# Local softmax of a gated cross-attention kernel: maxima added on VectorE, one exponential per head parity, queries scaled on GpSimd

## What was changed

The queries are multiplied by their inverse norms on GpSimd, in a new stage between the Newton step and their transpose. The negative maxima then go to an SBUF tile, VectorE adds them to the scores in PSUM, and one exponential without scale or bias covers the four heads of a half. The causal mask, an identity times a mask in bf16 that opens each bank of scores, is written in four 64x64 quarters instead of two 128x128 products. The wait of the Newton step for the exponentials falls away. `TURN` and `BANK` are new throughout, for the cross attention too.

```diff
@@ TensorE
             def q_transposed(j):
-                pe.wait_ge(A["adq"], j + 1)
+                pe.wait_ge(A["scq"], j + 1)
@@ score_product
-                for e in range(2):
-                    of_heads.append(bank[take("s", 2 * j + e)])
-                    nc.tensor.matmul(of_heads[e][:, 0:256].rearrange("p (c k) -> p c k", c=4), identb[:, :],
-                                     causal[:, None, :].to_broadcast([P, 4, SEQ]),
+                for to, e in ((0, 0), (1, 1), (0, 1), (1, 0)):
+                    if len(of_heads) == e:
+                        of_heads.append(bank[take("s", 2 * j + e)])
+                    r, q = slice(64 * e, 64 * e + 64), slice(64 * to, 64 * to + 64)
+                    nc.tensor.matmul(of_heads[e][q, 0:256].rearrange("p (c k) -> p c k", c=4), identb[r, r],
+                                     causal[r, None, :].to_broadcast([SEQ, 4, SEQ]),
                                      start=True, stop=False, skip_group_check=True)
@@ ScalarE, exps_f
-                for c in range(4):
-                    n = 2 * c + e
-                    last = act.activation(Pf[:, j % 2, c, e, :], bank[BANK["s"][i]][:, c * SEQ:(c + 1) * SEQ], ACT.Exp,
-                                          bias=fb[:, j % 2, n:n + 1], scale=rn[:, j % 2, n:n + 1])
-                last.then_inc(E[e], 1)
+                sv = bank[BANK["s"][i]][:, 0:256].rearrange("p (c k) -> p c k", c=4)
+                act.activation(Pf[:, j % 2, :, e, :], sv, ACT.Exp).then_inc(E[e], 1)
@@ VectorE, newton
+                wait(dve, A["nw"], 2 * j)
...
                 wait(dve, A["sc"], j - 1)
-                wait(dve, E[0], j - 1)
-                wait(dve, E[1], j - 1)
+                wait(dve, A["scq"], j - 1)
@@ VectorE, maxima_f
-                fm = bank[BANK["s"][i]][:, 256:260]
-                dve.tensor_reduce(fm, sv, AX.X, ALU.max, negate=True).then_inc(MA[e], 1)
+                dve.tensor_reduce(fm[:, j % 2, e, :], sv, AX.X, ALU.max, negate=True).then_inc(MA[e], 1)
                 dve.wait_ge(MA[e], j + 1)
-                dve.tensor_tensor(fb[:, j % 2, e:8:2], fm, rn[:, j % 2, e:8:2], ALU.mult).then_inc(BI[e], 1)
+                dve.tensor_tensor(sv, sv, fm[:, j % 2, e, :, None].to_broadcast([P, 4, SEQ]), ALU.add).then_inc(BI[e], 1)
@@ GpSimd
+            def queries_scaled(j):
+                pool.wait_ge(A["nw"], 2 * j + 2)
+                pool.wait_ge(A["adq"], j + 1)
+                q = qr[:, j % 2, 0, :, :]
+                pool.tensor_tensor(q, q, rn[:, j % 2, 0:8, None].to_broadcast([P, FH, DH]),
+                                   ALU.mult).then_inc(A["scq"], 1)
@@ TURN (a few of its lines), BANK is new in the same way
-    "keys_scaled": [1193, 1320, 1482, 1583, 2022, 2104, 2205, 2289],
-    "q_transposed": [1264, 1420, 1511, 1624, 2033, 2106, 2210, 2279],
+    "keys_scaled": [1236, 1396, 1503, 1610, 2021, 2100, 2171, 2266],
+    "queries_scaled": [1253, 1369, 1487, 1593, 2005, 2137, 2154, 2250],
+    "q_transposed": [1276, 1410, 1531, 1619, 2031, 2156, 2172, 2271],
```

More of the change, by code:

```diff
@@ L46 @@
     "row_stats": [213],
-    "wv_high": [234, 443],
+    "wv_high": [234, 266],
     "qk_product": [None, None, 238, 246],
[L49 to L54, removed]
@@ L55 @@
-    "queries": [None, None, None, None, 291, 320, 391, 404, 538, 549, 561, 581, 644, 823, 834, 863],
-    "layer_tables": [292],
[L57 to L96, removed]
@@ L97 @@
-    "norms_inverse": [1124, 1294, 1454, 1555, 2002, 2063, 2177, 2269],
-    "q_rotated": [1152, 1376, 1459, 1600, 1973, 2082, 2174, 2227],
-    "newton": [1156, 1306, 1475, 1571, 2015, 2097, 2192, 2282],
-    "keys_scaled": [1193, 1320, 1482, 1583, 2022, 2104, 2205, 2289],
-    "q_transposed": [1264, 1420, 1511, 1624, 2033, 2106, 2210, 2279],
-    "k_transposed": [1272, 1412, 1502, 1601, 2040, 2123, 2223, 2307],
-    "qT_out": [1277, 1441, 1525, 1637, 2046, 2145, 2248, 2292],
-    "value_product": [1280, 1435, 1519, 1558, 1971, 1982, 2095, 2175],
@@ L105 @@
[L105 to L138, removed]
@@ L139 @@
-    "gated_third": [1840, 1977, 2568, 2649],
-    "down": [1849, 1860, 1999, 2010, 2577, 2589, 2658, 2669],
-    "mlp_residual": [1866, 1877, 2020, 2055, 2642, 2655, 2675, 2686],
+    "wv_low": [246, 441],
+    "qk_high": [None, None, 251, 259],
+    "scores": [257, 274, 300, 388, 414, 433, 507, 564, 630, 673, 690, 840, 943, 969, 1063, 1087],
+    "qk_low": [None, None, 262, 273],
+    "maxima": [284, 296, 389, 410, 438, 455, 540, 606, 686, 698, 712, 918, 997, 1029, 1085, 1122],
+    "cross_values": [291, 354, 405, 461, 471, 555, 621, 749, 857, 911, 987, 1021, 1104, 1123, 1190, 1234],
@@ new lines @@
+    "layer_tables": [292],
+    "exps": [296, 344, 408, 434, 461, 549, 584, 637, 699, 731, 824, 970, 1019, 1046, 1097, 1155],
+    "cross_values_out": [307, 370, 490, 517, 527, 676, 743, 881, 928, 968, 1052, 1096, 1132, 1155, 1251, 1266],
+    "queries": [None, None, None, None, 319, 331, 342, 363, 524, 543, 591, 610, 707, 726, 737, 798],
+    "bias_gated": [324],
+    "reciprocals": [325, 420, 501, 537, 539, 578, 696, 742, 753, 760, 879, 1007, 1050, 1095, 1169, 1195],
+    "row_rstd": [330],
+    "queries_out": [None, None, None, None, 336, 371, 379, 387, 541, 576, 616, 628, 790, 798, 806, 815],
@@ new lines @@
+    "probs_normalised": [343, 424, 505, 541, 568, 628, 700, 746, 762, 813, 909, 1011, 1054, 1117, 1203, 1219],
+    "normalised": [None, None, 345, 380],
+    "probs_transposed": [376, 454, 536, 583, 602, 718, 783, 791, 867, 876, 962, 1080, 1114, 1162, 1227, 1291],
+    "keys_transposed": [None, None, 384, 450],
+    "keysT_out": [None, None, 395, 488],
+    "probsT_out": [399, 480, 550, 596, 666, 731, 796, 806, 904, 938, 1039, 1106, 1175, 1185, 1241, 1320],
+    "keysT_low": [None, None, 465, 502],
@@ new lines @@
+    "cross_mixed": [487, 496, 653, 662, 763, 772, 891, 900, 1001, 1010, 1142, 1151, 1206, 1215, 1330, 1357],
+    "weights_high": [521, 558, 584, 645, 900, 1071, 1360, 1722],
+    "add_bias": [594, 622, 806, 1154],
+    "weights_low": [601, 657, 717, 779, 1096, 1161, 1768, 1935],
+    "cross_mixed_out": [611, 624, 666, 725, 776, 785, 961, 966, 1015, 1150, 1194, 1207, 1220, 1229, 1352, 1370],
+    "cross_out": [810, 1030, 1243, 1379],
+    "cross_added": [846, 1068, 1281, 1417],
+    "x1_rstds": [864, 1087, 1300, 1436],
@@ new lines @@
+    "x1_normalised": [875, 1117, 1316, 1454],
+    "shifted": [887, 1138, 1326, 1460, 1849, 1857, 1984, 2091],
+    "hT_high": [896, 1147, 1336, 1470, 1859, 1868, 1994, 2102],
+    "hT_low": [915, 1165, 1343, 1476, 1864, 1879, 2012, 2114],
+    "k_product": [921, 1170, 1342, 1481, 1866, 1924, 2001, 2111],
+    "q_product": [932, 1179, 1368, 1498, 1875, 1934, 2020, 2133],
+    "k_squares": [939, 1186, 1359, 1499, 1882, 1986, 2027, 2143],
+    "k_rotary": [949, 1207, 1369, 1520, 1893, 2016, 2056, 2158],
@@ new lines @@
+    "q_squares": [950, 1199, 1384, 1514, 1893, 1968, 2047, 2177],
+    "causal": [958],
+    "q_rotary": [978, 1297, 1398, 1549, 1956, 1978, 2095, 2206],
+    "q_summed": [1009, 1226, 1433, 1539, 1912, 2035, 2075, 2196],
+    "k_summed": [1019, 1197, 1388, 1510, 1922, 2002, 2045, 2186],
+    "norms_clipped": [1049, 1239, 1452, 1568, 1934, 2055, 2089, 2225],
+    "norms_inverse": [1073, 1243, 1455, 1572, 1976, 2073, 2092, 2228],
+    "q_rotated": [1134, 1319, 1464, 1571, 1977, 2059, 2117, 2227],
@@ new lines @@
+    "newton": [1170, 1261, 1471, 1584, 1997, 2090, 2118, 2241],
+    "k_rotated": [1182, 1339, 1412, 1542, 1914, 2038, 2079, 2197],
+    "keys_scaled": [1236, 1396, 1503, 1610, 2021, 2100, 2171, 2266],
+    "queries_scaled": [1253, 1369, 1487, 1593, 2005, 2137, 2154, 2250],
+    "q_transposed": [1276, 1410, 1531, 1619, 2031, 2156, 2172, 2271],
+    "k_transposed": [1283, 1417, 1524, 1628, 2052, 2144, 2215, 2295],
+    "qT_out": [1288, 1423, 1551, 1632, 2055, 2169, 2217, 2288],
+    "kT_out": [1297, 1431, 1543, 1641, 2065, 2194, 2238, 2310],
@@ new lines @@
+    "value_product": [1298, 1425, 1471, 1593, 1970, 1991, 2122, 2223],
+    "score_product": [1313, 1439, 1567, 1644, 2098, 2183, 2245, 2319],
+    "maxima_f": [1330, 1347, 1458, 1479, 1589, 1612, 1665, 1678, 2123, 2136, 2226, 2246, 2268, 2290, 2334, 2347],
+    "values_out": [1339, 1486, 1530, 1610, 1997, 2035, 2185, 2296],
+    "exps_f": [1347, 1375, 1481, 1494, 1605, 1628, 1684, 1693, 2138, 2151, 2247, 2261, 2283, 2305, 2357, 2367],
+    "values_placed": [1350, 1497, 1541, 1621, 2008, 2046, 2196, 2307],
@@ new lines @@
+    "exps_summed": [1360, 1443, 1492, 1501, 1625, 1638, 1691, 1700, 2149, 2177, 2259, 2281, 2306, 2315, 2365, 2378],
+    "probs_normalised_f": [1386, 1455, 1520, 1530, 1637, 1649, 1703, 1712, 2187, 2218, 2283, 2293, 2318, 2328, 2377, 2389],
+    "probs_transposed_f": [1468, 1492, 1541, 1545, 1663, 1669, 1723, 1727, 2232, 2238, 2304, 2308, 2341, 2345, 2405, 2409],
+    "probsT_out_f": [1477, 1507, 1560, 1564, 1674, 1679, 1734, 1738, 2251, 2256, 2318, 2323, 2353, 2362, 2416, 2420],
```

(27 more changed lines are left out.)

## The program it belongs to

```python
q = l2norm(q) * qs
k = l2norm(k) * ksc
q, k = rotary_xpos(q, k)
# local_attention, q times 8:
sim = jnp.einsum('bhwid,bhwjd->bhwij', bq, bk)
sim = jnp.where(mask, -jnp.finfo(sim.dtype).max, sim)
attn = jax.nn.softmax(sim, axis=-1)
out = jnp.einsum('bhwij,bhwjd->bhwid', attn, bv)
```

## Baseline

| | |
|---|---|
| median of 3 runs | 165.16 us (165.11 to 165.63) |
| profiled execution | 167.46 us, span of its slowest core 165.6 us |
| PE (TensorE matmul) | 150.6 us busy, 91% |
| DVE (VectorE) | 121.5 us, 73% |
| ACT (ScalarE) | 119.3 us, 72% |
| POOL (GpSimd) | 93.0 us, 56% |

### Profiler output for the unedited kernel

How to read it: one execution, slowest core, us unless ns; L and a number is a source line. 1 busy time by engine, 2 the same in 40 slices (tenths; PEclk the granted TensorE clock), 3 DMA queues, 4 the chain that set the end, 5 groups by cost and what they waited for, 6 DMA issues and landing times. The chain is left out here.

```text
span 165.6 us, 4795 instructions; the slowest of 8 cores (162.6 to 165.6 us)
## 1 busy us (share of the span) xinstructions
PE 150.6 (91%) x1722; PEld 124.4 (75%) x1722; DVE 121.5 (73%) x353; ACT 119.3 (72%) x373; POOL 93.0 (56%) x117
## 2 busy tenths in 40 slices
PE   7769999999999999999999998799999977899773
PEld 2257999998989888979687766697977655588562
DVE  0468658786466669899999896667989998775651
ACT  5136497895494734972697999885879999985971
POOL 1214705829958227498747988514457788456600
PEclk9987999999999999999999999999999999999999
DMA  3889285000000240000010100200001110100002
GB/s 104 177 248 293 49 319 173 2 4 0 4 0 0 59 198 0 4 4 4 2 32 4 32 4 8 61 0 4 2 0 36 32 32 4 34 4 0 2 4 63
DMA packets 10637, 8.28 MB, mean 50 GB/s; under 512 B 4811, under 2 KB 9206, under 8 KB 10614
## 3 DMA queue, kind: packets, MB, share of 16 engines
q1 hardware_dynamic: 10468, 7.91, 16.7%
q10 hardware_dynamic: 146, 0.07, 0.2%
HBM read 6.66 MB, written 0.26 MB: 42 GB/s over the span
## 5 line engine op out<-in xcount | busy, mean ns | idle before, releaser
L881 ACT ACTIVATE Pr<-bank,mx 128x128 f32<-128x128 f32 x64 | 22.7, 379 | 7.2 <-DVE mx L1071 7.0
L1384 POOL TENSOR_TENSOR qr<-rab 128x512 f32<-128x512 f32 x16 | 20.5, 1284 | 11.7 <-DVE rab L1123 11.7
L1368 POOL TENSOR_TENSOR Pr<-Pr,rc 128x512 f32<-128x512 f32 x16 | 16.6, 1039 | 15.3 <-DVE rc L1076 15.3
L965 ACT ACTIVATE Pf<-bank,fb,rn 128x64 f32<-128x64 f32 x64 | 20.7, 420 | 0.2
L1123 DVE TENSOR_TENSOR rab<-bank,RT 128x1024 f32<-128x1024 f32 x16 | 19.2, 1218 | 1.4 <-ACT sq L944 1.3
L567 PE MATMUL bank<-KT,QP 128*128 128x128 f32 x128 | 17.0, 277 | 0.0
L567 PEld LDWEIGHTS bank<-KT,QP 128*128 128x128 f32 x128 | 15.7, 192 | 0.5
L1378 POOL TENSOR_TENSOR Pf<-Pf,fr 128x256 f32<-128x256 f32 x16 | 9.8, 614 | 9.2 <-DVE fr L1187 9.1
L1071 DVE TENSOR_REDUCE mx<-bank 128x4 f32<-128x512 f32 x16 | 10.9, 682 | 5.3 <-PE bank L573 5.3
L881 ACT ACTIVATION_READ_ACCUMULATOR Pr<-bank,mx 128x1 f32 x64 | 14.0, 218 | 0.0
L870 ACT ACTIVATE QP<-bank 128x512 f32<-128x512 f32 x16 | 9.7, 615 | 4.6 <-PE bank L539 4.2
(11 more groups left out here) (144 smaller groups left out, 467.1 us busy)
## 6 DMA issues: line engine op xcount, KB each, us to landing
W<-in_wqkv SPq DMA_DIRECT2D x2, 768.0 KB, 4.8
VX<-V SPq DMA_DIRECT2D x16, 64.0 KB, 2.1
W<-in_w SPq DMA_DIRECT2D x2, 341.0 KB, 5.3
pack<-in_pack SPq DMA_DIRECT2D x1, 552.0 KB, 9.3
Wv<-in_wv SPq DMA_DIRECT2D x2, 256.0 KB, 6.2
Wout<-in_wout SPq DMA_DIRECT2D x1, 512.0 KB, 8.2
Wo<-in_wo SPq DMA_DIRECT2D x2, 256.0 KB
XC<-in_ctx SPq DMA_DIRECT2D x2, 128.0 KB, 3.4
```

The costliest lines, as they stand in the source:

```text
L881: last = act.activation(Pr[:, u4, i, :], sv[:, i, :], ACT.Exp, bias=mx[:, u4, i:i + 1], accum_out=sm[:, u4, i:i + 1])
L965: last = act.activation(Pf[:, j % 2, c, e, :], bank[BANK["s"][i]][:, c * SEQ:(c + 1) * SEQ], ACT.Exp, bias=fb[:, j % 2, n:n + 1], scale=rn ...
L1368: pool.tensor_tensor(Pr[:, n % 4, :, :], Pr[:, n % 4, :, :], rc[:, n % 4, :, None].to_broadcast([P, 4, KEYS]), ALU.mult).then_inc(s_pn, 1)
L1384: return pool.tensor_tensor(qr[:, j % 2, w, :, :].rearrange("p h (s d) -> p h s d", s=2), cos, sin, ALU.add)
```

## Forecast, written ahead of the run

The prediction took ScalarE's queue to set the second layer's pace, with VectorE taking over after the change. Gains of 1.3 us there and 0.4 us in the first layer made 1.7 us, hence 163.5 us, range 161.6 to 165.4 us.

## Measured

The edit cost 0.99% of the run time.

The changed kernel took 167.84 us (167.49 to 168.14, 4 runs), the kernel before 165.39 us in the same rounds; the ratio is 1.0099 with a 95% interval of 1.0050 to 1.0148. It is slower by 1.0%, where 163.5 us was forecast.

A forecast was written before the change was run, and what follows sets the result against it.

The forecast's parts named there:

- The sizes: Local attention, both layers: one exponential 394 ns, addition 421 ns, scaling of queries 1042 ns, mask in quarters counted as nothing.
- the 14.4 us: ScalarE, local attention: one exponential replaces four, 0.9 us less for each of 16 halves.
- The step that failed first: Second layer: ScalarE's queue sets the pace, VectorE close behind and then taking over; 1.3 us gained there.
- The second step: First layer: most tiles run under cross attention that keeps TensorE full, so little shows; 0.4 us gained.
- The rival sentence: Second layer: VectorE's addition and GpSimd's scaling fall on the path, an in-order queue waits; 166.5 us, chance of slower 0.16.
- VectorE's 4.1 us: VectorE, local attention: an addition over 128x256 replaces the 163 ns product of maxima and norms, 0.26 us x 16 added.

The follow-up runs named there:

- an earlier form of them: Changed kernel with products of ones into unused columns ahead of five TensorE waits, including one in a score bank; 168.08 us, ratio 1.0122 to the kernel before.
- the last two jobs: Jobs holding the runs from the one that only moved two GpSimd stages onward; the kernel before takes 167.2 to 168.0 us there.

## Looking back

### Why the prediction was wrong

The forecast was 163.5 us, 1.7 us faster; measured were 167.84 against 165.39 us, ratio 1.0099.

**The main cause.** The change brings no gain at full clock, and on some cores it costs TensorE its clock on top. At full clock, from a copy of cross values at about 23 us to the last result, the changed kernel takes 138.1 to 138.2 us on seven cores and the kernel before 137.3: 0.8 us slower, where 1.7 us of gain was counted. The half clock comes on top: on at least one core in each profiled execution of the new kernel, and of its variants without a cure, TensorE falls to it near 130 us, and the slowest core sets the time. There the new order leaves TensorE idle for 1.59 us, as it waits for the residual of layer 0's last tile, which VectorE reaches at 127.5 us instead of 123.1. The core that fell took 1.26 us longer from the end of cross attention on than a core of the same execution that did not. In the four timed executions the slowest core is one that fell, by its mean clock of 0.985 to 0.989, and it is 0.6 to 1.1 us behind the slowest that did not, so of the 2.45 us this is the smaller part. The rest is lost at full clock: 0.8 us on every core, and more where a core starts late.

That idle time costs the clock is shown by filling it: with products that nothing uses in the idle stretches, all else equal (two GpSimd stages were moved in both kernels), the ratio to the kernel before fell from 1.0107 to 1.0014. Over the profiled executions, 8 of 32 cores of the four kernels in the new order and with the new softmax that were not filled fell near 130 us, and none of the 32 cores of the four that were filled. Several stretches were filled at once, so the 1.59 us are not singled out. And the fills came level only in jobs in which the kernel before had itself lost about 2 us to a lower clock in its first 40 us. At the clock of the measured result an earlier form of them kept every core from half clock near 130 us, and the time stayed at 168.08 us, ratio 1.0122.

**The sizes were right.** One exponential for four heads takes 388 ns (394 was put on it), the addition 433 ns (421), the scaling of queries 1044 ns (1042), the mask in quarters nothing more than before. ScalarE did save the 14.4 us that were counted.

**The step that failed first: that ScalarE's queue sets the pace of layer 1.** It was read off the busy shares, 11.48 us of 12 for ScalarE and 11.15 for VectorE. The prediction did name VectorE as close behind and still counted 1.3 us for layer 1. At full clock layer 1 and the last MLP gained 0.1 us, not 1.3 (50.46 us instead of 50.57). From 120 to 140 us a core at full clock has VectorE busy for 18.47 us of 20 before and 19.15 after, while ScalarE falls from 18.35 to 13.47: VectorE was as busy as ScalarE and got 4.3 us more over the kernel (6.9 instead of 2.6 for the addition). That VectorE is what holds layer 1 is read from these shares, and no run took work off it, so this stays open; that GpSimd is not was run: with its scaling cut from 1044 to 293 ns the stretch stayed at 50.52 us (50.46).

**The second step: that nothing but the softmax moves.** The prediction took its sum along one tile, counted 0.4 us of gain for the first layer, and counted nothing for the new order of the cross attention, which the change brings as well. On a core at full clock the cross attention takes 63.49 us from the copy of cross values on, instead of 62.06, and layer 0's attention behind it 24.18 instead of 24.67. The two are interleaved, so they are read together: 0.94 us lost, on every core at full clock. TensorE keeps this stretch full, as the prediction said, with 61.71 of the 62.06 us busy before; with the change it stands idle for 0.97 us of the cross attention instead of 0.35. Which of the moved stages costs this was not isolated by a run. A wait of the row norms for a 552 KB load spreads the start of this stretch over 1.2 us from core to core, but the kernel before has the same wait; moving it made no difference that can be measured.

**The rival sentence** (VectorE's 4.1 us and GpSimd's scaling on the path, and an in-order queue that waits, 166.5 us) had the direction and the in-order wait, but not the clock. GpSimd's scaling is not on the path, and whether VectorE's 4.1 us are was not run.

**Why the order came along.** The new softmax in the order of before took 175.68 us, with TensorE on one core waiting 4.9 us for scaled queries between 116 and 150 us; the old softmax in the new order took 178.08 us. Neither half could have been put in alone.

### What to carry to other kernels

Before a saving on one engine is counted, ask in that stretch how full the next engine is after the change, and how TensorE is kept fed there: an idle stretch that costs nothing by itself can cost a core half its clock for the products behind it, and with eight cores the time is that of the unlucky one. Where such a stretch can't be scheduled away, a few products into unused columns are a cheap test; here they took 0.4 us of a core's time and 1.5 us off the kernel's. They must not open a bank that holds a sum in progress: put behind the mask in a bank of scores, they changed the scores. A new order is a change of its own: mark the ends of the stages on a core at full clock in both traces, and the sum falls apart into its terms.

### What the runs showed of the hardware

An idle stretch of 1.59 us on TensorE was followed by half clock on some cores and not on others of the same execution, with the same instructions; stretches of 0.96 and 0.66 us close together were followed by it on four of eight cores, and in the kernel before one of 0.63 us on one of eight. The products behind the 1.59 us started every 0.43 us instead of 0.23 us, and the core ended 1.26 us later.

In the last two jobs the rows show a granted clock of 0.81 on both dies, for 15 us from about 20 us on cores 0 to 3 and for some 5 to 12 us on cores 4 to 7, in every profiled kernel, and in the jobs ahead of them in none. The kernel before, not profiled there, went from 165.2 to 167.2 us and more. The Trainium skill (TensorE: Matmul & The Clock Gate, "Seeing it yourself") names a peak-current limit that takes a whole die to 13/16 of the clock when several of its cores run dense products; the 0.81 and its coming die by die agree with that.
